# A graph network's edge sums: TensorE follows the gathers two groups on, and the ends of the walks are reordered

## The chip, the cores and the metric

The kernel runs on one core of one Trainium2 chip. The metric is the device time of one execution in microseconds (us), the median of several runs. PE is the engine of the matrix products (TensorE), DVE the vector engine, ACT the scalar engine, POOL the engine that issues the gathers here (GpSimd), SP the engine that issues plain transfers (SyncE).

## The reference

What is computed is a layernorm with ReLU, a batchnorm, and two graph convolutions, each of which sums the rows of a node's neighbours over 212,500 edges sorted by target node. N = 12500 nodes, D = 256 features, all float32.

```python
def _gin_conv(x, src, dst, n, W1, b1, gamma, beta, W2, b2):
    agg = jax.ops.segment_sum(x[src], dst, num_segments=n)
    h = x + agg
    h = jax.nn.relu(_batchnorm(h @ W1 + b1, gamma, beta))
    return jax.nn.relu(h @ W2 + b2)
...
h = jnp.maximum(_layernorm(x), 0.0)
h = _batchnorm(h, g0, b0)
h = _gin_conv(h, src, dst, n, W1a, b1a, g1, bt1, W1b, b1b)
h = jax.nn.relu(h)
h = _gin_conv(h, src, dst, n, W2a, b2a, g2, bt2, W2b, b2b)
return x + jax.nn.relu(h)
```

## The kernel before, in words

**Stages.** The program runs a setup, then for each of the two layers a walk over the edges and a dense stage over the 98 blocks of 128 nodes. The first layer's table of rows in HBM (`node_rows`) holds the layernorm's result, the second layer's the first's output.

**Groups.** The edges are cut into groups of 1024, each of 8 tiles of 128 edges: NG = 208 groups, of which the first NGR = 197 hold all edges as the input draws them. The groups 197 to 207 (85 gathers) serve only a general path for other inputs, which this input doesn't take. For them `mark_rest` (DVE, L1145 to L1149) adds a large number to their indices ahead of the walk of layer 0, so that their gathers at L521, which are issued with a check of bounds, move nothing. They are issued at and behind the end of a walk: PE hands out their places one by one as groups 193 to 196 are done, and the rest at L701.

**POOL** (`gather`, L503 to L527) issues one indirect DMA for each tile, 128 rows of 1 KB, into a ring of R = 4 slots of 8 tiles, with a semaphore for each tile (`tile_landed`). Ahead of the first tile of group g it waits until PE has summed group g-4, which had the slot before (`groups_done`, L513).

**SP and ACT.** In 60 groups of each layer (`SP_GROUPS`: 9, 12, 15, 18, 21, and then 33, 36, ... 195) POOL gathers 7 tiles only. The 128 rows of the eighth are fetched one by one, 64 by SP (L416) and 64 by ACT, into one of two buffers of their own (`sp_rows`); SP waits at L411 or its like until the group that had the buffer before is done.

**PE** (`sum_tiles`, L589, called by `sum_group`, L615) waits for each tile and multiplies it with a 0/1 matrix that DVE has placed (L1050, for group g+2 behind the add of g). Between two tiles stands a product that nobody reads (L612, `fill`), which keeps PE at work. With the last tile it raises `groups_done`. Then come the products of the blocks whose sums are whole: two transposes of a block (L639, L641), and the first matrix of the layer (`first_product`, L654, L658).

**DVE** (`walk`, L1156 on) adds each group's sums into `acc` (`add_group`, L1167), takes the transposed block over for PE (`take_sum`, L1175 to L1180), keeps PE's products (`keep_z`, L1187) and measures them for the batchnorm (L1004). `sum_early` (L1195 to L1206) aggregates the statistics of the first BN_EARLY = 94 blocks; it stands between the walk's loop and its last group.

**The last group.** Group 196's sum carries the work of the blocks before it between its tiles (L687): ahead of tile 1 the transposes, ahead of tiles 2 and 4 the first products, which wait for DVE's `take_sum`.

**Dense stage.** For each block PE multiplies (L743), DVE adds the bias and clamps (L1292, L1296), and SP stores to the table. POOL issues the rest of the 85 gathers beside it.

Whatever order the engines have among themselves is that of the code: each engine's instructions run in the order written, and semaphores tie them.

## Time and profile before

| | |
|---|---|
| median of 3 runs | 6008.17 us (6004.63 to 6020.76) |
| profiled execution, its time | 6022.68 us |
| profiled execution, its span | 6020.9 us |
| mean granted clock of PE | 0.781 |
| PE busy | 3727.5 us (62%) |
| POOL busy | 3076.9 us (51%), 3202 gathers of 954 ns |
| DVE busy | 1474.9 us (24%) |
| ACT busy | 302.1 us (5%) |
| PE's products of tiles (L609) | 6064, 2031.4 us |
| PE's fills (L612) | 5166, 1714.8 us |
| DMA, mean | 81 GB/s |

No engine is busy for more than two thirds of the span, so shares of busy time don't tell what sets it. One reads it from the chain of waits, and then from the timelines of one stretch: a timeline's row has its start, its length, the engine, the line, the operation with what it writes and reads, a count of like instructions run together, and in brackets the idle time just before with what ended it. "issue" there is time in which the engine waited for nothing that the profile shows, "remote" an end that comes from another engine without a name. The layers' walks last from about 90 to 2867 us and from about 3044 to 5836 us of the span.

### The profile page before, as it was taken

The page shows a single profiled execution, that of the slowest core. Times are in us where ns is not written, and L with a number is a line of the kernel's source. Part 1 is how long each engine was busy: PE and PEld are TensorE (multiplying, and loading weights), DVE is VectorE, ACT ScalarE, POOL GpSimd, SP SyncE. Part 2 cuts the span into 40 slices and gives each one's busy share as a digit, 9 for nine tenths or more (in the row PEclk, how much of TensorE's full clock was granted, in tenths as well). Part 3 has the DMA queues.
Part 4 walks back from the last instruction along what each step waited for, and adds up shares of the span by engine and source line. Part 5 has one row for each costly group of instructions (what it writes and reads, how often), then busy time and mean ns, then how long its engine had stood idle before and what let it go on. Part 6 is the DMA issues. An engine that isn't in the chain of part 4 may idle for free.

```text
span 6020.9 us, 72565 instructions
## 1 busy us (share of the span) xinstructions
PE 3727.5 (62%) x15086; PEld 2985.5 (50%) x15086; DVE 1474.9 (24%) x3331; ACT 302.1 (5%) x708; POOL 3076.9 (51%) x3227
## 2 busy tenths in 40 slices
PE   2767765666666666666567675655656565565655
PEld 2546553455555555455345564444545454454544
DVE  6622332121211212112322221111111111111125
ACT  4200000000000000000322000000000000000004
POOL 4656555555454545454456655454545455454552
PEclk8878876777787778777678887777777777777877
DMA  7233222222222222222133332222222222222215
GB/s 239 81 87 90 80 77 73 75 73 75 71 77 71 76 70 75 70 75 56 50 108 89 87 86 75 71 76 69 74 71 76 70 73 75 69 74 69 77 48 159
DMA packets 253783, 487.35 MB, mean 81 GB/s; under 512 B 76269, under 2 KB 155497, under 8 KB 253331
## 3 DMA queue, kind: packets, MB, share of 16 engines
q0 software_dynamic: 153696, 397.70, 23.1%
q1 hardware_dynamic: 83708, 77.02, 4.2%
q10 hardware_dynamic: 15927, 7.90, 0.5%
q14 instruction: 327, 2.68, 0.1%
q8 instruction: 125, 2.05, 0.1%
HBM read 466.05 MB, written 38.49 MB: 84 GB/s over the span
## 4 chain that ended last, share of the span: by engine, by line
SPq 53%; issue 35%; PE 5%; another core or an unknown queue 3%; DVE 1%; DMA 1%; ACT 1%; POOL 0%; DVEq 0%
SPq L416 46%; SPq L411 7%; PE agg_ps L609 2%; PE mm_ps L743 2%; PE set_ps L612 1%; ACT acc L780 1%; DMA rows<-in_x 1%; DVE work L1292 0%; PE mm_ps L654 0%; DMA work<-node_rows 0%; DVE acc L1298 0%; PE mm_ps L658 0%; DMA acc<-in_x 0%; POOL rows L521 0%
## 5 line engine op out<-in xcount | busy, mean ns | idle before, releaser
L521 POOL DMA_INDIRECT rows<-node_rows,edge_ints x3202 | 3056.2, 954 | 2790.7 <-PE agg_ps L609 1285.9
L609 PE MATMUL agg_ps<-rows,onehot 128*128 128x257 f32 (+1 forms) x6064 | 2031.4, 421 | 207.7 <-issue 197.6
L612 PE MATMUL set_ps<-bias_b,ident 128*128 128x256 f32 x5166 | 1714.8, 413 | 153.7 <-issue 152.2
L609 PEld LDWEIGHTS agg_ps<-rows,onehot 128*128 128x128 f32 x6064 | 1246.5, 212 | 480.6 <-issue 293.8
L612 PEld LDWEIGHTS set_ps<-bias_b,ident 128*128 128x128 f32 x5166 | 1087.3, 211 | 384.2 <-issue 206.8
L1167 DVE SCALAR_TENSOR_TENSOR acc<-agg_ps,in_first,acc 128x257 f32 (+1 forms) x394 | 190.9, 485 | 4137.2 <-remote 2087.2
L609 PE MATMUL agg_ps<-work,onehot 128*128 128x257 f32 (+1 forms) x240 | 140.3, 685 | 1571.6 <-DMA work<-node_rows 1569.2
L609 PEld LDWEIGHTS agg_ps<-work,onehot 128*128 128x128 f32 x240 | 59.1, 301 | 1625.2 <-DMA work<-node_rows 1621.6
L1050 DVE TENSOR_TENSOR onehot<-dst_all,lane_ps 128x1024 f32<-128x1024 f32 x394 | 476.9, 1211 | 1.5 <-issue 1.5
L654 PE MATMUL mm_ps<-work,w_a 128*128 128x128 f32 x1568 | 295.5, 331 | 53.4 <-issue 28.8
L654 PEld LDWEIGHTS mm_ps<-work,w_a 128*128 128x128 f32 x1568 | 268.6, 236 | 95.0 <-issue 40.9
L743 PE MATMUL mm_ps<-w_b,work 128*128 128x256 f32 x784 | 199.6, 416 | 153.3 <-issue 93.4
L793 ACT ACTIVATE bn_root<-bn_var 128x2 f32<-128x2 f32 x3 | 0.6, 203 | 5330.3 <-DVE bn_var L1026 2684.1
L743 PEld LDWEIGHTS mm_ps<-w_b,work 128*128 128x128 f32 x784 | 150.4, 208 | 202.1 <-issue 141.5
L1167 DVE SCALAR_TENSOR_TENSOR acc<-agg_ps,in_second,acc 128x257 f32 (+1 forms) x394 | 187.6, 476 | 0.0
L853 ACT ACTIVATE work<-acc,bn_shift,bn_scale 128x128 f32<-128x128 f32 x392 | 167.8, 485 | 162.7 <-remote 123.9
L1187 DVE TENSOR_SCALAR acc<-mm_ps,vec 128x128 f32<-128x128 f32 x392 | 118.6, 344 | 115.1 <-remote 68.0
L1292 DVE TENSOR_TENSOR work<-mm_ps,bias_b 128x256 f32<-128x256 f32 x196 | 83.2, 424 | 181.1 <-remote 126.4
L658 PE MATMUL mm_ps<-degree_row,shift_row 1*128 1x128 f32 x392 | 115.4, 381 | 0.0
L1004 DVE BATCH_NORM_STATS2 bn_stats<-acc 128x6 f32<-128x128 f32 x392 | 93.0, 279 | 7.4 <-issue 7.4
L639 PE MATMUL tr_ps<-ident,acc 128*128 128x128 f32 x392 | 89.7, 317 | 7.3 <-issue 5.0
L836 ACT ACTIVATE acc<-acc,self_scale 128x257 f32<-128x257 f32 (+1 forms) x196 | 79.3, 494 | 195.4 <-issue 155.3
(162 smaller groups left out, 831.4 us busy)
## 6 DMA issues: line engine op xcount, KB each, us to landing
work<-node_rows SPq DMA_DIRECT2D x7680, 1.0 KB
work<-node_rows ACTq DMA_DIRECT2D x7680, 1.0 KB
rows<-node_rows,edge_ints POOLq DMA_INDIRECT x3202
node_rows<-acc SPq DMA_DIRECT2D x27, 896.0 KB
acc<-in_x SPq DMA_DIRECT2D x13, 896.0 KB, 11.7
rows<-in_x SPq DMA_DIRECT2D x13, 896.0 KB
out<-acc SPq DMA_DIRECT2D x13, 896.0 KB
acc<-in_x SPq DMA_DIRECT2D x1, 768.0 KB
```

The costliest lines, as they stand in the source:

```text
L411: _, found = nc.values_load_multi_w_load_instructions(sp_src[g % P:g % P + 1, g // P, at_lane:at_lane + SP_AT], engines=(mybir.EngineType. ...
L416: sp.dma_start(sp_bytes[lane:lane + 1, n % SP_BUFS, 0:ROW_BYTES], table_bytes[layer][0:1, bass.ds(at_byte, ROW_BYTES)]).then_inc(row_lande ...
L521: pool.indirect_dma_start(tile_of(slot, j, D), None, tables[layer][:, :], bass.IndirectOffsetOnAxis(src_all[:, g * G + j:g * G + j + 1], 0 ...
L609: mm = pe.matmul(to, lanes_of[:, t, :], at_tile, start=(t == 0), stop=(t == FILLED[g] - 1))
L612: pe.matmul(set_ps[:, 0:D], ident[:, :], bias_b[layer][:, :], start=True, stop=True)
L654: mm = pe.matmul(to, w_a[layer][:, k, o * P:(o + 1) * P], feat_major[:, par, k, :], start=(o == 0 and k == 0), stop=(last and k == KC - 1 ...
L658: mm = pe.matmul(to, shift_row[0:1, o * P:(o + 1) * P], degree_row[0:1, par, :], start=False, stop=last, skip_group_check=True)
L743: mm = pe.matmul(mm_ps[b % 2][:, 0:D], feat_major[:, b % CH, k, :], w_b[layer][:, k, :], start=(k == 0), stop=(k == KC - 1))
L853: ins = act.activation(feat_major[:, b % CH, k, :], half_block(b, k), ACT.Relu, bias=bn_shift[:, k:k + 1], scale=bn_scale[:, k:k + 1])
L1050: dve.tensor_tensor(onehot[:, g % 2, :, :], dst_all[:, g * G:(g + 1) * G].unsqueeze(2).to_broadcast([P, G, P]), lane_ps[:, 0:P].unsqueeze( ...
L1167: dve.scalar_tensor_tensor(to, agg_ps[g % 2][:, 0:width], lanes[:, g:g + 1], to, ALU.mult, ALU.add).then_inc(sums_added, 1)
L1187: ins = dve.tensor_scalar(half_block(b, k), mm_ps[b % 2][:, k * P:(k + 1) * P], vec[:, 2 + 3 * layer, k:k + 1], None, ALU.add)
```

## The change

1. **BEHIND.** Ahead of tile t of group g PE also waits until tile t of group g+2 has landed (of group g+1 for g from 185 to 190, of none after that). The wait is left out where that group has no such gathered tile.
2. **Fills.** The last group's sum has no fills.
3. **sum_early.** BN_EARLY is 92 in place of 94, and the aggregation stands in the loop behind group 193 in place of behind the loop.
4. **mark_rest.** The mark on the groups 197 to 207 is made behind `begin_walk(1)` in place of ahead of `walk(0)`, and their gathers have the check of bounds and the wait for the mark in layer 1 alone. In layer 0 they read rows of the table.
5. In the general path a wait is moved, which doesn't run with this input.

```diff
@@ -86,6 +86,9 @@
 TILES = [G - 1 if g in SP_GROUPS else FILLED[g] for g in range(NG)]
 
 
+BEHIND = [2 if g < NGR - 12 else 1 if g < NGR - 6 else 0 for g in range(NGR)]
+
+
 PAIR_GROUPS = 5
 PAIRS_AT = [range(NPAIR * g // PAIR_GROUPS, NPAIR * (g + 1) // PAIR_GROUPS) for g in range(PAIR_GROUPS)]
 
@@ -95,7 +98,7 @@
 PREP_AT = [{i + PAIR_GROUPS - 1: i for i in range(PREP_STAGES)}, {2 * i + 40: i for i in range(PREP_STAGES)}]
 
 
-BN_EARLY = NB - 4
+BN_EARLY = NB - 6
 
 LAST_PIECES = [(0, 3), (3, 5), (5, 6), (6, 7)]
 
@@ -105,7 +108,7 @@
 
 assert NB % (2 * CH) == 0 and TAIL < GE and NG < NC_G * P
 assert E - N + FIRST_NODE + NODE_TOL <= NGR * GE and STEP + 2 * REACH < 2 ** SHIFTS
-assert BLOCKS_REACHED[SP_GROUPS[2]] <= SELF_FIRST and BLOCK_END[BN_EARLY - 1] + 4 < NGR and len(BLOCKS_AFTER[NGR - 1]) == 2 and max(len(x) for x in BLOCKS_AFTER[:NGR - 1]) == 1
+assert BLOCKS_REACHED[SP_GROUPS[2]] <= SELF_FIRST and BLOCK_END[BN_EARLY - 1] + 4 <= NGR - 4 and len(BLOCKS_AFTER[NGR - 1]) == 2 and max(len(x) for x in BLOCKS_AFTER[:NGR - 1]) == 1
 assert max(PREP_AT[0]) < PLAIN - R and max(PREP_AT[1]) < P - R
 
 F32 = mybir.dt.float32
@@ -507,7 +510,7 @@
                     slot, before = SLOT[g], SLOT_BEFORE[g]
                     if layer == 0 and g in (PLAIN, P):
                         pool.wait_ge(src_plain, 1 if g == PLAIN else 2)
-                    if layer == 0 and g == NGR:
+                    if layer == 1 and g == NGR:
                         pool.wait_ge(rest_marked, 1)
                     if before is not None:
                         pool.wait_ge(groups_done, layer * NG + before + 1)
@@ -517,7 +520,8 @@
                         elif before is None and layer and slot >= R - 2:
                             pool.wait_ge(tile_landed[slot][j], last_landed(0, slot, j))
 
-                        limits = dict(bounds_check=NPAD - 1, oob_is_err=False) if g >= NGR else {}
+
+                        limits = dict(bounds_check=NPAD - 1, oob_is_err=False) if layer == 1 and g >= NGR else {}
                         pool.indirect_dma_start(
                             tile_of(slot, j, D), None, tables[layer][:, :],
                             bass.IndirectOffsetOnAxis(src_all[:, g * G + j:g * G + j + 1], 0), **limits
@@ -586,11 +590,13 @@
             def walk(layer):
                 width = D + 1 if layer == 0 else D
 
-                def sum_tiles(to, lanes_of, g, later=None, beside=(), fill=False):
+                def sum_tiles(to, lanes_of, g, later=None, beside=(), fill=False, behind=0):
 
                     for t in range(FILLED[g]):
                         if t in beside:
                             beside[t]()
+                        if behind and t < TILES[g + behind]:
+                            pe.wait_ge(tile_landed[SLOT[g + behind]][t], landed(layer, g + behind, t))
                         if t < TILES[g]:
                             at_tile = tile_of(SLOT[g], t, width)
                             count = landed(layer, g, t)
@@ -616,7 +622,7 @@
 
                     pe.wait_ge(onehot_ready, layer * NGR + g + 1)
                     sum_tiles(agg_ps[g % 2][:, 0:width], onehot[:, g % 2, :, :], g, beside=beside,
-                              fill=not (layer == 0 and g in SET_TAKEN)).then_inc(groups_done, 1)
+                              fill=g < NGR - 1 and not (layer == 0 and g in SET_TAKEN), behind=BEHIND[g]).then_inc(groups_done, 1)
 
                 def prep_product(c, i):
 
@@ -1146,6 +1152,9 @@
 
                 rest = src_all[:, NGR * G:NG * G]
                 dve.wait_ge(src_ready, 1)
+                for slot in range(R - 2, R):
+                    for j in range(G):
+                        dve.wait_ge(tile_landed[slot][j], last_landed(0, slot, j))
                 dve.tensor_scalar(rest, rest, beyond[:, 0:1], None, ALU.add).then_inc(rest_marked, 1)
 
             def begin_walk(layer):
@@ -1230,7 +1239,8 @@
                         blocks(keep_z, g - 2)
                         blocks(take_sum, g - 1)
                         blocks(measure_early, g - 4)
-                    sum_early()
+                        if g == NGR - 4:
+                            sum_early()
                     blocks(take_sum, NGR - 2)
                     blocks(keep_z, NGR - 3)
                     blocks(keep_z, NGR - 2)
@@ -1251,7 +1261,6 @@
                         dve.wait_ge(windows_loaded, 16 * WINDOW_DMAS[0])
                         dve.sem_inc(windows_free, 1)
                         dve.sem_inc(src_plain, NC_G)
-                        dve.wait_ge(windows_loaded, 16 * sum(WINDOW_DMAS))
                     with dve.Fori(0, NG) as g:
                         with dve.Fori(0, NB // 2) as i:
                             for j in range(2):
@@ -1268,6 +1277,8 @@
                                 to = acc[:, bass.ds((i * 2 + j) * DP, width)]
                                 dve.tensor_tensor(to, to, agg_ps[j][:, 0:width], ALU.add).then_inc(pairs_added, 1)
                     dve.wait_ge(pairs_added, (layer + 1) * NALL + 2)
+                    if layer == 0:
+                        dve.wait_ge(windows_loaded, 16 * sum(WINDOW_DMAS))
                     for b in range(NB):
                         take_sum(b)
                         keep_z(b)
@@ -1300,10 +1311,10 @@
 
             dve.wait_ge(walk_ready, 1)
             begin_walk(0)
-            mark_rest()
             walk(0)
             dense(0)
             begin_walk(1)
+            mark_rest()
             walk(1)
             dense(1)
```

What the change moves, at three places; the names in brackets are the semaphores that a row waits on.

PE in the middle of the walk of layer 0, group 103 (slot 3 of the ring; group 105, two on, has slot 1; `tile_landed3_1` is tile 1 of slot 3). Before:

```order
L609 MATMUL agg_ps<-rows,onehot 128x257 [waits tile_landed3_1]
L612 MATMUL set_ps<-bias_b,ident 128x256
L609 MATMUL agg_ps<-rows,onehot 128x257 [waits tile_landed3_2]
L612 MATMUL set_ps<-bias_b,ident 128x256
L609 MATMUL agg_ps<-rows,onehot 128x257 [waits tile_landed3_3]
```

And now:

```order
L615 MATMUL agg_ps<-rows,onehot 128x257 [waits tile_landed3_1,tile_landed1_1]
L618 MATMUL set_ps<-bias_b,ident 128x256
L615 MATMUL agg_ps<-rows,onehot 128x257 [waits tile_landed3_2,tile_landed1_2]
L618 MATMUL set_ps<-bias_b,ident 128x256
L615 MATMUL agg_ps<-rows,onehot 128x257 [waits tile_landed3_3,tile_landed1_3]
```

The rows stand as they did; each product of a tile has a second wait, on the same tile of the slot two groups on.

DVE at the end of the walk of layer 0, from the add of group 195 to that of group 196. Before:

```order
L1167 SCALAR_TENSOR_TENSOR acc<-agg_ps,in_second,acc 128x257
L1187 TENSOR_SCALAR acc<-mm_ps,vec 128x128 x2
L1004 BN_STATS bn_stats<-acc 128x6 x2
L1201 MEMSET bn_stats 128x2
L1203 BN_AGGR bn_stats<-bn_stats 128x2 x2
L1206 TENSOR_SCALAR bn_stats<-bn_stats 128x2
L1175 COPY degree_row<-tr_ps 1x128
L1177 TENSOR_SCALAR work<-tr_ps,bn_scale 128x128 x2
```

And now:

```order
L1176 SCALAR_TENSOR_TENSOR acc<-agg_ps,in_second,acc 128x257
L1196 TENSOR_SCALAR acc<-mm_ps,vec 128x128 x2
L1010 BN_STATS bn_stats<-acc 128x6 x2
L1184 COPY degree_row<-tr_ps 1x128
L1186 TENSOR_SCALAR work<-tr_ps,bn_scale 128x128 x2
```

The aggregation (L1201 to L1206, now L1210 to L1215) has gone from between the measures and the take-over for PE; it stands two groups ahead, behind the add of group 193.

PE in the last group of layer 1, group 196, from its tile 3 (slot 0 of the ring) to its last; `mm_ps` is where a block's first products go. Before:

```order
L609 MATMUL agg_ps<-rows,onehot 128x256 [waits tile_landed0_3]
L612 MATMUL set_ps<-bias_b,ident 128x256
L654 MATMUL mm_ps<-work,w_a 128x128 [waits z_kept,sum_taken]
L654 MATMUL mm_ps<-work,w_a 128x128 x3
L609 MATMUL agg_ps<-rows,onehot 128x256 [waits tile_landed0_4]
L612 MATMUL set_ps<-bias_b,ident 128x256
L609 MATMUL agg_ps<-rows,onehot 128x256 [waits tile_landed0_5]
L612 MATMUL set_ps<-bias_b,ident 128x256
L609 MATMUL agg_ps<-rows,onehot 128x256 [waits tile_landed0_6]
L612 MATMUL set_ps<-bias_b,ident 128x256
L609 MATMUL agg_ps<-rows,onehot 128x256 [waits tile_landed0_7]
```

And now:

```order
L615 MATMUL agg_ps<-rows,onehot 128x256 [waits tile_landed0_3]
L660 MATMUL mm_ps<-work,w_a 128x128 [waits z_kept,sum_taken]
L660 MATMUL mm_ps<-work,w_a 128x128 x3
L615 MATMUL agg_ps<-rows,onehot 128x256 [waits tile_landed0_4]
L615 MATMUL agg_ps<-rows,onehot 128x256 [waits tile_landed0_5]
L615 MATMUL agg_ps<-rows,onehot 128x256 [waits tile_landed0_6]
L615 MATMUL agg_ps<-rows,onehot 128x256 [waits tile_landed0_7]
```

The products that wait for `sum_taken` keep their place between the tiles 3 and 4; the fills are gone.

## Rows read from the trace of the kernel before

**Rows 1.** the page's part 4, the chain that ended last, by line: shares of the span.

```profile
SPq L416 46%; SPq L411 7%; PE agg_ps L609 2%; PE mm_ps L743 2%; PE set_ps L612 1%; ACT acc L780 1%; DMA rows<-in_x 1%; DVE work L1292 0%; PE mm_ps L654 0%; DMA work<-node_rows 0%; DVE acc L1298 0%; PE mm_ps L658 0%; DMA acc<-in_x 0%; POOL rows L521 0%
```

**Rows 2.** timeline of SP, 1515:1522 and 1545:1552: start, length, engine, line, operation, count.

```profile
1515.27 7.15 SPq L416 DMA_DIRECT2D work<-node_rows  x7
...
1545.10 7.11 SPq L416 DMA_DIRECT2D work<-node_rows  x22
```

**Rows 3.** timeline of DVE, 1500:1556; in brackets the idle time before and its releaser.

```profile
1511.52 0.49 DVE L1167 SCALAR_TENSOR_TENSOR acc<-agg_ps,in_first,acc 128x257 f32 x1 [14.62 <-PE agg_ps L609]
...
1523.44 0.49 DVE L1167 SCALAR_TENSOR_TENSOR acc<-agg_ps,in_first,acc 128x257 f32 x1 [9.22 <-remote]
...
1554.93 0.49 DVE L1167 SCALAR_TENSOR_TENSOR acc<-agg_ps,in_first,acc 128x257 f32 x1 [16.57 <-PE agg_ps L609]
```

**Rows 4.** timeline of PE, 1500:1556.

```profile
1512.25 1.23 PE L609 MATMUL agg_ps<-rows,onehot 128*128 128x257 f32 x2
...
1520.09 0.60 PE L609 MATMUL agg_ps<-rows,onehot 128*128 128x257 f32 x2
...
1522.53 0.70 PE L609 MATMUL agg_ps<-rows,onehot 128*128 128x257 f32 x2
...
1529.74 0.70 PE L609 MATMUL agg_ps<-rows,onehot 128*128 128x257 f32 x2
...
1553.56 1.23 PE L609 MATMUL agg_ps<-work,onehot 128*128 128x257 f32 x2 [13.43 <-DMA work<-node_rows]
```

**Rows 5.** timeline of POOL, 1490:1548.

```profile
1501.63 0.95 POOL L521 DMA_INDIRECT rows<-node_rows,edge_ints  x1 [0.30 <-issue]
...
1511.65 0.94 POOL L521 DMA_INDIRECT rows<-node_rows,edge_ints  x1 [9.08 <-PE agg_ps L609]
...
1520.39 0.95 POOL L521 DMA_INDIRECT rows<-node_rows,edge_ints  x1 [0.30 <-issue]
...
1523.58 0.94 POOL L521 DMA_INDIRECT rows<-node_rows,edge_ints  x1 [2.23 <-remote]
...
1535.69 0.94 POOL L521 DMA_INDIRECT rows<-node_rows,edge_ints  x1 [2.42 <-remote]
```

**Rows 6.** waits of SP's queue: us in total, times, longest.

```profile
SPq L411 <- PE agg_ps L609: 76.2, 14, 33.3
SPq L411 <- remote: 41.3, 2, 41.1
```

**Rows 7.** timelines of POOL, PE and DVE, start of layer 1, 3040:3092.

```profile
3044.13 0.96 POOL L521 DMA_INDIRECT rows<-node_rows,edge_ints  x1 [87.03 <-DMA node_rows<-acc]
...
3047.05 1.19 PE L609 MATMUL agg_ps<-rows,onehot 128*128 128x256 f32 x2 [5.96 <-DMA rows<-node_rows,edge_ints]
...
3089.51 0.48 DVE L1167 SCALAR_TENSOR_TENSOR acc<-agg_ps,in_first,acc 128x256 f32 x1 [44.81 <-PE agg_ps L609]
```

**Rows 8.** timelines of DVE and PE, end of layer 1's walk, 5812:5836.

```profile
5820.37 2.69 DVE L1203 BATCH_NORM_AGGREGATE bn_stats<-bn_stats 128x2 f32<-128x564 f32 x1
...
5826.21 1.64 PE L654 MATMUL mm_ps<-work,w_a 128*128 128x128 f32 x8 [2.88 <-DVE work L1180]
...
5829.34 0.99 PE L609 MATMUL agg_ps<-rows,onehot 128*128 128x256 f32 x2
...
5830.17 0.59 PE L612 MATMUL set_ps<-bias_b,ident 128*128 128x256 f32 x2
...
5830.60 0.59 PE L609 MATMUL agg_ps<-rows,onehot 128*128 128x256 f32 x2
...
5832.21 0.48 DVE L1167 SCALAR_TENSOR_TENSOR acc<-agg_ps,in_first,acc 128x256 f32 x1 [3.71 <-PE agg_ps L609]
```

**Rows 9.** timeline of PE, end of layer 0's walk, 2850:2868.

```profile
2857.49 0.71 PE L654 MATMUL mm_ps<-work,w_a 128*128 128x128 f32 x4 [1.25 <-DVE work L1177]
```

**Rows 10.** timelines of DVE and POOL, dense stage of layer 0, 2900:2968.

```profile
2920.46 0.42 DVE L1292 TENSOR_TENSOR work<-mm_ps,bias_b 128x256 f32<-128x256 f32 x1 [10.45 <-issue]
...
2956.10 1.00 POOL L521 DMA_INDIRECT rows<-node_rows,edge_ints  x1 [0.30 <-issue]
```

## The prediction

> **What bounds the kernel now.** I start from the chain of waits. Nearly half of the span, 46%, is SP's queue at L416 and 7% is L411 [rows 1]: there SP issues the single-row fetches (64 for each group of `SP_GROUPS`) or waits to; no other line has over 2%. The timeline of SP says why that is slow: in 7.15 us in which POOL issues gathers SP gets 7 rows out, in 7.11 us in which POOL is idle it gets 22 [rows 2]. So SP's rate is set by how long POOL is busy.
>
> The timelines of DVE, PE and POOL then show one period of three groups. The add that follows a group with a fetched tile comes at 1511.52 and again at 1554.93 [rows 3], so a period is 43.4 us; 60 groups of each layer have such a tile. In it PE sums group 103 from 1512.25, group 104 from 1522.53, group 105 from 1529.74, and then stands for 13.43 us, until the fetched rows of 105 have landed [rows 4]. POOL issues 106 from 1511.65 to 1520.39, 107 from 1523.58, 108 from 1535.69 [rows 5]: bursts of up to 8 gathers, 1.25 us each, at 12 us distance, of which 2.23 us are a pause. And one thing more: PE's last tile of 103 starts at 1520.09 and takes 0.60 [rows 4], yet DVE's add of it starts only at 1523.44, after 9.22 us idle [rows 3], and POOL's next burst 0.14 us later [rows 5]. The burst ended at 1520.39 + 0.95 = 1521.34. So what PE signals while POOL is in a burst acts only 2.1 us after the burst, for DVE and for POOL alike, and a PE that ends later within the burst costs nothing.
>
> Where no group has a fetched tile (22 to 32, and 0 to 8), POOL's 12 us a group bound the walk, and SP waits there at L411: 76.2 + 41.3 = 117.5 us in both layers together [rows 6].
>
> **The change, part by part.** The profiled execution took 6022.7 us, 14.5 above the median of the runs, 6008.2. I make the sum against the first and take the 14.5 off at the end.
>
> *The wait on tile t of group g+2.* How long a gather takes to land: the first of layer 1 is issued at 3044.13, and PE, which waited for it, starts at 3047.05 [rows 7], so 2.9 us. In the period: the last gather of group 105 is issued at 1501.63 [rows 5], landed at 1504.5, and PE(103) starts 7.7 us after that [rows 4]. The first gather of 106, issued 1511.65, has landed at 1514.6; PE(104) begins at 1522.53, 7.9 us later. The first of 107, issued 1523.58, has landed at 1526.5; PE(105) begins at 1529.74, 3.2 us later. PE and POOL both take near 8 to 10 us for a group, so the distance holds to the last tile. The wait is met before PE comes to it, three times in each period: 0 us. The cover is those 3.2 to 7.9 us; were it gone, PE(105) still has the 13.43 us ahead of the fetched rows. Behind the waiting matmul stand the fills and the products of the blocks, which nobody waits for in that idle time.
>
> At a layer's start the wait does bind, as four groups are gathered in one burst. In layer 1 PE(0) starts at 3047.05; with the change its tiles follow group 2's gathers, 16 gathers or 20 us later. The last gather of group 2 is the 24th (3044.13 + 23 x 1.25 = 3072.9), that of group 3 the 32nd (3082.9); with 2.9 for landing and 0.7 for the product PE(0) ends at 3076.5 and PE(1) at 3086.5. DVE's add of group 0 comes only at 3089.51, after 44.81 us idle [rows 7], since the burst hides the signal: both are in time. I put down +1 for layer 1 and +2 for layer 0, where PE also has the layernorm's transposes in these groups (no row prices how these get in each other's way); the ends are 0 and +20 each, with all of the shift uncovered, and the first is nearer, by the 44.81 us of cover.
>
> Two waits where one was: no row shows a second wait's cost. Below 0 it can't be, as it only adds work; above, the nearest row is the 0.30 us that POOL takes from one issue to the next [rows 5]: 2.4 us a group, 7.2 a period, again under the 13.43 us. I take 0.
>
> *The end of the walk of layer 1.* Two aggregations of 2.69 us each, as the first at 5820.37 has it, lie ahead of the take-over for which PE's products stand until 5826.21, 2.88 us [rows 8]. Moved two groups ahead they fall into DVE's idle time, and the products could come 5.3 us sooner, but for the three tiles ahead of them, which PE begins only as the aggregation did: -4.7. Three of the last group's seven fills stand behind these products; a step of PE is 0.83 us where the clock is low (5829.34 to 5830.17) and 0.43 where it is high (5830.17 to 5830.60) [rows 8]: -1.3 to -2.5, and I take -2.3, since a PE that has just stood is at the low one. The other four go where PE waits for DVE: 0. Group 196's add (5832.21 [rows 8]) then comes at about 5825: -7, between -4 (the clock stays low for the tiles) and -8. Nothing lies beside it; all of it is on the path.
>
> *The end of layer 0.* There the products stand only 1.25 us [rows 9], and gathers of group 198 that now fetch real rows stand beside it, so that the signal of PE's transposes may come late: -6 to +4; -1.
>
> *The gathers of groups 197 to 207 in layer 0.* 85 gathers fetch 11 MB that nobody reads, mostly beside the dense stage. DVE gets one block in 11.2 us there, 10.45 of them idle [rows 10], because POOL's 69 gathers behind the walk hide PE's signals. An out-of-bounds gather takes 1.00 us there [rows 10], one within bounds 0.95 [rows 5]: 69 x 0.05 = 3.4 us less of burst, and four blocks fewer done ahead of its end, which cost about as much afterwards: 0. The ends are -4, and +15 if the 11 MB slow the stage's stores by a sixth of those 90 us; before, these gathers move nothing, so no row shows it, and the first is nearer, as the stage waits for signals and not for stores. The mark moves to layer 1's start, where DVE idles 44.81 us: 0. One later fetch of layer 0 that waits for a shifted group: +1.
>
> Sum: +2 +1 +1 -1 -7 = **-4**: 6018.7 against the profiled 6022.7, **6004** against the runs.
>
> **Against it, a rule.** PE's clock first, as rows show it: steps of 0.83 and 0.43 us [rows 8] are the two levels, 1.2 and 2.4 GHz, and the products just behind the stand of 13.43 us take 1.23 us where others take 0.70 [rows 4]. The Trainium skill, "TensorE: Matmul & The Clock Gate", section "HAM oscillation — how this bites in real kernels", tells of a kernel whose matmuls are broken up by waits for transfers and which falls back to the lower clock each time; by it a PE that is paced by landings, as the change has it, would cost what rival C gives. The trace agrees that the clock is low behind a stand; where the new wait is met beforehand, as above, there is no new stand.
>
> **Rivals.**
> A (faster). PE's later end falls into POOL's pause instead of into its burst, acts at once, and the pause of 2.23 us goes. 12 groups a layer where POOL bounds: 24 x 2.2 = 53 us, well inside the 117.5 that SP waits there: 6018.7 - 53 - 14.5 = 5951. For it: PE's end is only 0.7 us ahead of the burst's end (1520.7 against 1521.3). Against: the pause also stands where PE had long been done.
> B (slower). The new wait puts PE's end past the burst and its pause, so POOL's next burst starts later by one to three us. It decides once PE's last tile ends over 2.7 us later than now in the groups where POOL bounds; with 2.2 us in 24 groups: 6018.7 + 53 - 14.5 = 6057. For it: there PE has no idle 13 us, and a landing comes 2.9 us after its issue. Against: it waits on group g+2, and the burst that hides its end is that of g+3.
> C (slower). PE stays at the low clock. A period has 23 gathered tiles and 20 fills, 43 x 0.83 = 36 us, with 8 for the blocks' products and 2 for the row tile 46 us, against 43.4: 2.6 x 108 periods (54 a layer from group 33 to 195) = 281, so 6285.
> D (no change that can be told). The 11 MB hold the dense stage of layer 0 by the +15 above: 6019.
>
> **How the numbers follow.** Forecast 76%, A 10%, B 8%, C 1%, D 5%. About 0.3%, 18 us, can be told from no change: 5990 to 6026. Forecast and D are within it save at their edges: 3% of them fall below, 2% above. Faster 0.13, same 0.76, slower 0.11. The range: below, all terms at their low ends (-1 -5 -2 -1 -1 -4 = -14 from the sum) and a quarter of A's 53 us, 5976; above, one start of a layer uncovered (+18) and half of D's 15, 6030. Outside lie A, B and C, 19%, each of them but for its edge.
>
> **What would show it right or wrong.** Right: a period still of 43.4 us, with 13 us of stand before the fetched rows; PE waiting on gathers only in groups 0 and 1; the 2.88 us gone and group 196's add about 7 us sooner after the last fetched rows of the walk. Wrong: a period other than 43.4; bursts at 10 us distance (A) or over 13 (B) between groups 22 and 32; a granted clock below that of before in the middle of the walk (C); a dense stage of layer 0 longer by over 5 us (D).

## The result, and the profile after

The changed kernel takes **6073.9 us** in the median (6061.8 to 6084.6, 8 runs), beside 6006.0 us of the kernel before in the same comparison: ratio **1.011**, 95% interval 1.0095 to 1.0124. That is 68 us slower, above the range of 5976 to 6030 and against the direction. The profiled execution has a span of 6080.6 us, 59.7 over the 6020.9 of before, so what is sought is some 60 us.

Two lines of the page after, its first and the chain by line, which answers to [rows 1]:

```profile
span 6080.6 us, 74988 instructions
...
SPq L419 45%; SPq L414 7%; PE agg_ps L615 2%; PE mm_ps L749 2%; POOL rows L525 1%; PE set_ps L618 1%; ACT acc L786 1%; DMA rows<-in_x 0%; DVE bn_stats L1010 0%; PE mm_ps L660 0%; DVE work L1303 0%; ACT work L859 0%; DVE acc L1309 0%; PE mm_ps L664 0%
```

The chain is as it was: SP's issuing of single rows (L419, was L416) at 45% of a longer span. No line with a share of over 0% is new, PE's products of tiles are at 2% as before, and the granted clock is 0.782 (0.781). But the first line counts 74988 instructions where before had 72565: 2423 more. The last groups' 14 fills went (56 instructions, as a fill stands in the trace as two products and two weight loads) and 85 register moves of POOL; 8 waits came on DVE, and **2556 wait instructions on PE**: 2556 + 8 - 56 - 85 = 2423. A product carries one wait itself; what it waits for beyond that stands in an instruction of its own. The list of PE's instructions ahead of the prediction writes the second wait on the product's own row, which hides that.

DVE's adds behind groups 102 to 105 and behind group 180, which answer to [rows 3], of after:

```profile
1522.28 0.49 DVE L1176 SCALAR_TENSOR_TENSOR acc<-agg_ps,in_first,acc 128x257 f32 x1 [17.16 <-PE agg_ps L615]
...
1534.12 0.49 DVE L1176 SCALAR_TENSOR_TENSOR acc<-agg_ps,in_first,acc 128x257 f32 x1 [9.13 <-remote]
...
1546.16 0.49 DVE L1176 SCALAR_TENSOR_TENSOR acc<-agg_ps,in_first,acc 128x257 f32 x1 [9.12 <-remote]
...
2670.52 0.49 DVE L1176 SCALAR_TENSOR_TENSOR acc<-agg_ps,in_first,acc 128x257 f32 x1 [17.84 <-PE agg_ps L615]
```

and of before, the add behind group 180:

```profile
2640.11 0.49 DVE L1167 SCALAR_TENSOR_TENSOR acc<-agg_ps,in_first,acc 128x257 f32 x1 [15.80 <-PE agg_ps L609]
```

From group 102 to group 180 there are 26 periods. Before: (2640.11 - 1511.52 [rows 3]) / 26 = 43.41 us. After: (2670.52 - 1522.28) / 26 = 44.16 us. A period is 0.75 us longer in the mean, and the distance between the two kernels grows with the number of periods. By the adds it is 1.8 us at group 60 of layer 0, 33.6 at group 190, 36.9 at group 22 of layer 1 and 62.3 at its group 190. What follows takes 2.6 off.

POOL's bursts of the same period, which answer to [rows 5]:

```profile
1522.41 0.95 POOL L525 DMA_INDIRECT rows<-node_rows,edge_ints  x1 [11.61 <-PE agg_ps L615]
...
1534.25 0.95 POOL L525 DMA_INDIRECT rows<-node_rows,edge_ints  x1 [2.12 <-remote]
...
1546.29 0.95 POOL L525 DMA_INDIRECT rows<-node_rows,edge_ints  x1 [2.32 <-remote]
```

They come 12 us apart with pauses of 2.12 and 2.32 us, as before. The time is added to the long pause, 11.61 us here. Over 41 periods of layer 0 (groups 60 to 183) the long pause is 11.59 us in the mean, before 10.94: that is 0.65 of the 0.7 us. In the long pause POOL waits for the group whose last rows SP fetches. So SP gets its 64 rows out later, though its own instructions are the same and POOL's bursts are as long as before (27.9 us a period in both).

PE's waits, after (us in total, times, longest), and the same line of before:

```profile
PE agg_ps L615 <- DMA work<-node_rows: 1591.4, 108, 22.4
...
PE agg_ps L615 <- DMA rows<-node_rows,edge_ints: 42.0, 34, 25.9
```

```profile
PE agg_ps L609 <- DMA work<-node_rows: 1569.2, 108, 27.3
```

PE waits for gathers 42.0 us in all (before 6.7), 25.9 of them in one wait; for the fetched rows 22 us longer than before. Most of the new waits are met beforehand, as forecast, but not all: of the wait instructions on PE 110 last over 0.1 us (before none), 176 us together. One at the start of layer 1 lasts 20.1 us, and 60 fall in the middle of the walks (900 to 2700 and 3800 to 5550 us), the longest of these 2.7 us. Whether they cost the walk anything is asked below, in e11.

### The profile page after: what moved, and what is told of

It is laid out like the page before. It is cut to its first block, busy times and chain, and to the rows that moved or that the text cites. A ratio compares the mean times of both kernels' runs of the same rounds, so it can differ in the third digit from the quotient of the medians.

```text
span 6080.6 us, 74988 instructions
## 1 busy us (share of the span) xinstructions
PE 3749.5 (62%) x15058; PEld 2959.2 (49%) x15058; DVE 1474.3 (24%) x3331; ACT 302.4 (5%) x708; POOL 3080.6 (51%) x3227
## 4 chain that ended last, share of the span: by engine, by line
SPq 52%; issue 34%; PE 6%; another core or an unknown queue 3%; DVE 2%; POOL 1%; ACT 1%; DMA 1%; DVEq 0%; PEld 0%
SPq L419 45%; SPq L414 7%; PE agg_ps L615 2%; PE mm_ps L749 2%; POOL rows L525 1%; PE set_ps L618 1%; ACT acc L786 1%; DMA rows<-in_x 0%; DVE bn_stats L1010 0%; PE mm_ps L660 0%; DVE work L1303 0%; ACT work L859 0%; DVE acc L1309 0%; PE mm_ps L664 0%
## 5 line engine op out<-in xcount | busy, mean ns | idle before, releaser
L615 PE MATMUL agg_ps<-rows,onehot 128*128 128x257 f32 (+1 forms) x6064 | 2052.0, 425 | 251.5 <-issue 202.5
L615 PEld LDWEIGHTS agg_ps<-rows,onehot 128*128 128x128 f32 x6064 | 1233.9, 212 | 599.4 <-issue 332.7
```

The costliest lines, as they stand in the source:

```text
L615: mm = pe.matmul(to, lanes_of[:, t, :], at_tile, start=(t == 0), stop=(t == FILLED[g] - 1))
```

## The experiments

Three theories: each added wait instruction costs SP something while POOL is in a burst (**W**); PE's being paced by later landings costs it (**P**); the moved ends with their real gathers do (**E**). All ratios below are to the kernel before on the same chip.

### Part by part (e1, e2)

e1 keeps the ends and sets `BEHIND` to 0 throughout; e2 has the waits and the old ends.

```diff
-BEHIND = [2 if g < NGR - 12 else 1 if g < NGR - 6 else 0 for g in range(NGR)]
+BEHIND = [0 for g in range(NGR)]
```

> Only the ends of the change, no wait on later groups. Theory W (each further wait instruction on PE takes something from SP's issuing of single rows while POOL is in a burst): the waits are gone, so the period goes back to 43.4 us, ratio to before 0.998 to 1.000 (about 6000). Theory P (PE's later sums, that is the pacing itself, slow SP): the same here, 0.998 to 1.000. Theory E (the moved ends, the real gathers above all, cost it): 1.008 to 1.011.

> Only the wait on tile t of group g+2, the ends as before. W and P: ratio 1.010 to 1.012 (about 6070), SP's mean step within POOL's bursts 0.93 to 0.95 us against 0.89 before. E: 1.000.

e1: **1.0003** (0.9990 to 1.0017). e2: **1.0121** (1.0102 to 1.0140). The loss is in the waits; E falls. The ends alone show no gain, though -8 (-7 and -1) was forecast for them; the interval allows 6 us at most.

### Waits that hold nothing (e3), and one wait a group (e4)

```diff
+                        if behind and t < TILES[g - 1]:
+                            pe.wait_ge(tile_landed[SLOT[g - 1]][t], landed(layer, g - 1, t))
```

> The kernel before with one further wait for each tile, on the same tile of the group before, which PE has already waited for: as many wait instructions as in the change, none of which can hold PE. W: ratio 1.010 to 1.012, SP's step within bursts as in the change. P and E: 0.998 to 1.002.

e4 has the change's wait at the last tile alone:

```diff
+                        if behind and t == min(TILES[g], TILES[g + behind]) - 1:
+                            pe.wait_ge(tile_landed[SLOT[g + behind]][t], landed(layer, g + behind, t))
```

> The kernel before with the wait on group g+2 at one tile of a group alone, the last: the end of a group is paced as in the change, with an eighth of the wait instructions. W: ratio 1.001 to 1.002 (68 us / 8 = 8.5 us). P: 1.010 to 1.012. E: 1.000.

e3: **1.0105** (1.0088 to 1.0122). Waits on what PE has long waited for cost as much as those of the change. e4: **1.0021** (1.0007 to 1.0036), just above W's 1.001 to 1.002 and far from P. So it is the instructions, not what they wait for.

### The pacing without the instructions (e11)

The wait for tile t of group g+2 is given to the fill that stands ahead of tile t and has no wait of its own yet (tile 0's goes into the instruction that already holds the wait for the group's placing; 25 groups of layer 0, which have no fills, go without):

```diff
                         if fill and t < FILLED[g] - 1:
+                            if behind and t + 1 < TILES[g + behind]:
+                                pe.wait_ge(tile_landed[SLOT[g + behind]][t + 1], landed(layer, g + behind, t + 1))
                             pe.matmul(set_ps[:, 0:D], ident[:, :], bias_b[layer][:, :], start=True, stop=True)
```

> The wait on tile t of group g+2 as in the change, ends as before, but carried by the fill ahead of tile t, so that no wait instruction is added: the pacing of the change alone. W: ratio 0.999 to 1.002. P: 1.008 to 1.012.

**0.9999** (0.9988 to 1.0011), with 72565 instructions, as many as before. In this trace, too, 111 wait instructions of PE last over 0.1 us, 154 us together. PE paced as in the change costs nothing that can be measured. P falls.

### Number of waits or number of instructions, and which engine (e6, e7)

e6 puts two met waits at each tile, e7 seven or eight of them on DVE behind the work of each group:

```diff
+                            if t:
+                                pe.wait_ge(tile_landed[SLOT[g - 1]][t - 1], landed(layer, g - 1, t - 1))
```

```diff
+                        for t in range(TILES[g]):
+                            dve.wait_ge(tile_landed[SLOT[g]][t], landed(layer, g, t))
```

> The kernel before with two further waits for each tile, both met beforehand (some 4800 wait instructions in place of 2544). W: twice the cost of the first, ratio 1.018 to 1.024, SP's step within bursts near 0.98. Rival (the program's layout or one wait a tile as such, not their number): 1.009 to 1.012 as with one.

> The kernel before with about 3000 further waits, all met beforehand, on DVE, 7 or 8 behind the work of each group, none on PE. Theory S-any (any engine's semaphore instructions take from SP in a burst): ratio 1.008 to 1.014. Theory S-PE (PE's alone): 0.998 to 1.003, unless DVE itself ends a wait later.

e6: **1.0108** (1.0091 to 1.0125), against the 1.018 to 1.024 that I had written down for W. But its page counts 75109 instructions, and so does e3's: one wait instruction holds two waits, so that e6 has twice the waits and the same 2544 instructions. The doubling of waits did not double the instructions; what it shows is that the price goes by instructions and not by waits. e7: **1.0084** (1.0067 to 1.0100) with 1450 instructions on DVE (74015 - 72565). Wait instructions on DVE cost too, no less each than those on PE.

### Inside and outside of POOL's bursts (e8, e9)

e8 gathers a period's met waits ahead of the fetched tile, behind a wait for the last gather of POOL's last burst. e9 gives that wait to a product that nobody reads, so that the order is fixed:

```diff
                             at_tile = sp_rows[:, buf, 0:width]
+                            if idle:
+                                pe.wait_ge(tile_landed[SLOT[g + 3]][G - 2], landed(layer, g + 3, G - 2))
+                                pe.matmul(set_ps[:, 0:D], ident[:, :], bias_b[layer][:, :], start=True, stop=True)
+                                for h in range(g - 3, g):
+                                    for j in range(TILES[h]):
+                                        pe.wait_ge(tile_landed[SLOT[h]][j], landed(layer, h, j))
```

> The kernel before with as many met waits on PE as the change has, but all of a period together, ahead of the fetched tile, behind a wait for the last gather of POOL's last burst: PE runs them where POOL is idle. Theory B (a wait instruction costs SP only within POOL's bursts): 0.998 to 1.003, SP's step within bursts 0.89. Rival (each costs SP wherever it runs): 1.008 to 1.012.

> As e8, but PE first stands in a product that nobody reads until the last gather of POOL's last burst has landed, and runs the period's met waits behind it, so that they fall outside POOL's bursts for certain. Theory B (a wait instruction costs only where it runs inside a burst): ratio 0.999 to 1.001. Rival (wherever it runs, and e8's 1.0028 is the price of its 1274 instructions): 1.002 to 1.004 again.

e8: **1.0028** (1.0016 to 1.0041), at the upper edge of theory B's range and below its rival's. In its trace most of the 1274 instructions still run inside a burst, since the order in which they wait was not fixed. e9, with 1224 of them: **0.9977** (0.9968 to 0.9986). No cost, even a small gain, which I had not expected and which no run here explains. The stand of PE that e9 adds was not run without the wait instructions, so a price of theirs outside of bursts that the gain hides is not excluded. The length of the program as such is not what costs: e9 has 1632 instructions more than the kernel before. Its waits of PE, by what ended them:

```profile
PE agg_ps L615 <- DMA work<-node_rows: 737.3, 104, 28.4
PE set_ps L607 <- DMA rows<-node_rows,edge_ints: 683.9, 100, 9.0
```

The fill at L607 waits for gathers 683.9 us in 100 periods; with the 737.3 us left for the fetched rows that is about PE's stand of before, cut in two; the wait instructions come behind it, while POOL is idle.

### Taking instructions away (e10)

The rule should work downwards too. e10 removes wait instructions that the kernel before has: a fill moves ahead of tile 0 and carries the wait for the group's placing, one fill more carries that for a block's kept products, waits that earlier ones imply go, and DVE waits for its own last add at the register load.

```diff
+                    if fill:
+                        pe.matmul(set_ps[:, 0:D], ident[:, :], bias_b[layer][:, :], start=True, stop=True)
                     for t in range(FILLED[g]):
...
-                    dve.wait_ge(sums_added, 2 * (layer * NGR + g))
-                    dve.wait_ge(self_added, layer * NB + BLOCKS_REACHED[g])
+                    dve.wait_ge(sums_added, 2 * (layer * NGR + g))
+                    if g == 0 or BLOCKS_REACHED[g] > BLOCKS_REACHED[g - 1]:
+                        dve.wait_ge(self_added, layer * NB + BLOCKS_REACHED[g])
+                    col = dve.value_load(at(group_col, g), min_val=0, max_val=(NB - 1) * DP)
```

> The kernel before with fewer wait instructions than it has, all order kept: on PE the wait for a group's placing is carried by a fill that moves ahead of tile 0, that for a block's kept products by one fill more, and waits that earlier ones imply are left out; on DVE the wait for its own last add stands ahead of the register load. Some 700 fewer on PE, some 300 on DVE. W (each takes 25 to 35 ns from SP's rows): 25 to 30 us less, ratio 0.994 to 0.997. Rival (only added instructions cost, by the program's layout or length): 1.000.

**0.9941** (0.9926 to 0.9957): 730 fewer on PE, 202 fewer on DVE, 173 fills more, 31 us less. The granted clock is higher than before (0.790), but so it is in e11 (0.795), which gains nothing.

### One table for all of them

From the traces, layer 0, 900 to 2700 us: the wait instructions of PE and DVE that begin inside a burst of POOL, per period; how many of a period's 64 rows SP issues inside bursts; the mean step from one row issue of SP to the next, inside bursts and outside of them (steps under 2 us); the mean period, from PE's last tile of one group with fetched rows to that of the next.

| kernel | wait instructions added | in bursts, per period | rows in bursts, per period | SP's step in bursts, us | outside, us | period, us | ratio |
|---|---|---|---|---|---|---|---|
| e10, fewer | -932 | 1.7 | 34.6 | 0.761 | 0.379 | 43.01 | 0.994 |
| e9, outside | +1224 | 7.0 | 34.2 | 0.777 | 0.377 | 43.21 | 0.998 |
| e11, on fills | 0 | 7.0 | 34.0 | 0.780 | 0.373 | 43.27 | 1.000 |
| before | 0 | 7.0 | 33.4 | 0.783 | 0.365 | 43.45 | 1 |
| e4, one a group | +382 | 8.8 | 32.6 | 0.793 | 0.361 | 43.75 | 1.002 |
| e8, together | +1274 | 16.1 | 33.2 | 0.803 | 0.369 | 43.60 | 1.003 |
| e3, met | +2544 | 17.9 | 31.6 | 0.807 | 0.362 | 43.98 | 1.011 |
| e6, met twice | +2544 | 18.0 | 31.4 | 0.827 | 0.366 | 44.06 | 1.011 |
| after | +2556 | 17.7 | 31.6 | 0.812 | 0.367 | 44.16 | 1.011 |
| e7, on DVE | +1450 | 17.5 | 31.4 | 0.833 | 0.362 | 44.14 | 1.008 |

The traces come from several chips, on which the kernel before took 6011 us (e3, e4), 6006 us (e6, e7, e8) and 5998 us (e9, e10, e11), so a difference of 0.2 us in the period between two such groups tells nothing; e9 and e10 are best read against e11.

Outside of bursts SP's step does not follow the number of waits. Inside it rises with it, loosely, from 0.761 to 0.833. The number of rows says more: those of the 64 that don't come out in the bursts are issued in the pauses, at some 0.37 us each. Before, 33.4 come out in the bursts, after, 31.6, and 1.8 x 0.37 = 0.7 us is what the period grew by. Down the table the period follows this column to within 0.2 us.

An added wait instruction that runs inside a burst costs the walk (44.16 - 43.45) / (17.7 - 7.0) = 0.066 us in layer 0; in layer 1, where from 3800 to 5700 us the period goes from 43.80 to 44.22 and the number from 6.3 to 17.5, 0.04 us. That is not one fixed price: e8 has 9.1 more of them in bursts and loses 0.2 rows. They run some twelve in a row at the start of the third burst; but e7's run up to four in a row at the start of bursts and cost as much as the change's, so what makes e8's cheap stays open.

### PE without fills (e5)

e5 asks whether any instruction of PE costs SP. It leaves out the fills, which nothing reads.

```diff
-                              fill=not (layer == 0 and g in SET_TAKEN)).then_inc(groups_done, 1)
+                              fill=False).then_inc(groups_done, 1)
```

> The kernel before without any of PE's fills (5166 products of PE that nobody reads, two instructions each). Theory I (any further instruction of PE costs SP's issuing in a burst): the period falls, by far more than the waits cost, ratio under 0.99. Theory S (only semaphore instructions do): SP's step within bursts stays at 0.89, and PE, at its lower clock, is hidden by its 13 us of stand: 0.995 to 1.005. If the clock decides: 1.01 and more.

**1.0408** (1.0391 to 1.0426). The page's first line and the granted clock:

```profile
span 6257.9 us, 62233 instructions
...
core 0: 6257.9 us, clock 0.672
```

10332 instructions fewer, and SP gains nothing inside a burst: in the first 8 us of a period's first burst it issues 12.6 rows, where before it issues 12.9, after 12.3 and in e10 13.2. Products and weight loads are not what costs. The expectation gives a ratio over 1.01 to the clock, but PE is not late: it stands 2375 us for the fetched rows, before 1569. The period grew to 45.61 us for another reason. POOL's bursts of one period:

```profile
1616.65 0.94 POOL L521 DMA_INDIRECT rows<-node_rows,edge_ints  x1 [14.15 <-PE agg_ps L609]
...
1628.56 0.94 POOL L521 DMA_INDIRECT rows<-node_rows,edge_ints  x1 [2.23 <-remote]
...
1661.95 0.94 POOL L521 DMA_INDIRECT rows<-node_rows,edge_ints  x1 [14.95 <-PE agg_ps L609]
```

PE, which has fewer products to run, ends a group at 1629.60, 1.0 us into POOL's burst, and DVE's add follows at 1631.07; the third burst follows the second without a pause, and there is one short pause a period where before had two (1.93 in the mean). SP issues a row each 0.36 us in the pauses, and ever fewer as a burst goes on (5.8 in the first 2 us of a period's first burst, 1.0 in 2 us behind its first 8). So only 27.1 rows come out in bursts that before gave 33.4, and 6.3 x 0.36 = 2.3 us is about what the period grew by, 2.2. Rival A saw only a gain in a pause that goes; where rows are fetched, which is most of the walk, it is a loss by this reading, which was not tried with the pause alone. The clock fell to 0.672 of full speed, that is more time at the lower of its two levels; the Trainium skill, "TensorE: Matmul & The Clock Gate", section "HAM oscillation — how this bites in real kernels", tells of matmuls broken up by waits for transfers that fall back to it, and this trace, with 2375 us of such waits, agrees. The changed kernel, whose stands are near those of before (1591 us), kept 0.782.

### Where the gain of the ends went (e12, e15, e16)

In e1 group 196's add comes 6.0 us sooner after group 190's in layer 1 than before (74.4 against 80.4 us; in the other kernels with the old ends and fills, e2 to e4 and e6 to e11, it is 77.7 to 80.2), near the forecast, and yet nothing is left. The changed kernel, with 71.2 us, shows why. DVE behind the walk of layer 1, PE's last products there, and POOL:

```profile
5885.32 0.48 DVE L1176 SCALAR_TENSOR_TENSOR acc<-agg_ps,in_first,acc 128x256 f32 x1 [1.22 <-issue]
...
5894.20 0.61 DVE L1196 TENSOR_SCALAR acc<-mm_ps,vec 128x128 f32<-128x128 f32 x2 [5.26 <-issue]
...
5906.91 0.61 DVE L1196 TENSOR_SCALAR acc<-mm_ps,vec 128x128 f32<-128x128 f32 x2 [12.10 <-remote]
```

```profile
5887.21 2.16 PE L660 MATMUL mm_ps<-work,w_a 128*128 128x128 f32 x16 [0.30 <-DVE work L1189]
```

```profile
5879.07 1.00 POOL L525 DMA_INDIRECT rows<-node_rows,edge_ints  x1 [8.31 <-PE agg_ps L615]
...
5880.38 1.00 POOL L525 DMA_INDIRECT rows<-node_rows,edge_ints  x1 [0.30 <-issue]
```

Of before, the same places:

```profile
5836.18 0.61 DVE L1187 TENSOR_SCALAR acc<-mm_ps,vec 128x128 f32<-128x128 f32 x2 [0.28 <-PE mm_ps L654]
```

```profile
5834.09 2.05 PE L654 MATMUL mm_ps<-work,w_a 128*128 128x128 f32 x16 [0.30 <-DVE work L1180]
```

```profile
5835.29 0.99 POOL L521 DMA_INDIRECT rows<-node_rows,edge_ints  x1 [6.80 <-PEq L701]
```

Before, POOL's gathers of the groups behind the walk begin at 5835.29, while PE's last products run, and DVE takes the last of these at 5836.18, 0.04 us after PE's end. After, the walk ends so soon that POOL is still in the burst that began at 5879.07 and goes on without a pause. PE's last products end at 5889.37, and DVE, idle for 5.26 and then for 12.10 us, takes them only at 5894.20 and 5906.91. Earlier in the same burst PE's signals act at once: group 196's last product ends at 5885.17, and DVE's add begins at 5885.32. The batchnorm's figures (the reciprocal at L875, was L869) come 26.5 us behind group 196's add, before 11.1. The rest of that burst is over sooner, so part is given back in the dense stage: from that add to the end of the span it is 195.3 us, before 188.7.

To test it, e12 issues the 85 gathers of the groups 197 to 207 in the general path alone; e15 adds the change's ends to that, and e16 is e12 again beside it.

```diff
-                for g in range(NG):
+                for g in range(NGR):
+                    gather_group(g)
+                if layer == 0:
+                    pool.wait_ge(rest_marked, 1)
+                with pool.If(pool.value_load(is_general[0:1, 0:1], min_val=0, max_val=1) == 1):
+                    for g in range(NGR, NG):
+                        gather_group(g)
```

> The kernel before with the 85 gathers of the groups 197 to 207 in the general path alone, so that POOL is idle in both dense stages. If POOL's burst is what holds DVE there at one block in 11 us (theory H), each dense stage loses some 60 to 85 us: ratio 0.972 to 0.982. If the stores to the table or the reads of x bound these stages (rival): 0.992 to 1.000.

> The change's ends (no fills in the last group, the aggregation moved), without its waits and without the gathers of the groups 197 to 207. If those gathers took back what the ends give (theory H): 5 to 9 us below the same kernel with the old ends, e16, and in layer 1 the batchnorm's figures come within 12 us of group 196's add. If the ends give nothing by themselves: level with e16 within 3 us.

> e12 once more on the same chip as e15, for the comparison with it: ratio 0.972 to 0.976.

e12: **0.9738** (0.9722 to 0.9754). The 90 us behind layer 0's walk, with the columns of time, then busy us and count of PE, its weight loads, DVE, ACT and POOL, clock, DMA share and GB/s. e12:

```profile
2854.00:2944.00 90.00, 81.63 (x373) 64.90 (x374) 67.27 (x198) 77.04 (x183) 0.00 (x0) 0.94 0.33 114
```

before, the 90 us and what follows:

```profile
2867.00:2957.00 90.00, 23.68 (x66) 15.34 (x64) 11.45 (x39) 14.15 (x35) 68.73 (x69) 0.56 0.06 11
2957.00:3043.00 86.00, 77.91 (x344) 61.84 (x344) 63.81 (x177) 69.91 (x162) 0.10 (x1) 0.93 0.40 139
```

after, the same:

```profile
2900.00:2990.00 90.00, 24.89 (x60) 16.16 (x59) 10.65 (x36) 13.38 (x33) 64.93 (x69) 0.54 0.38 111
2990.00:3075.00 85.00, 78.15 (x348) 62.10 (x348) 64.55 (x179) 70.76 (x164) 0.00 (x0) 0.94 0.41 140
```

With POOL silent the 90 us hold nearly all of the dense stage, 81.63 us of PE; before, POOL's 69 gathers leave 23.68 us of PE in them and the work follows later. The dense stage of layer 0 takes 85.0 us from its first block to its last, before 161.8. Before against after also shows that the 11 MB of real reads cost nothing there: 111 GB/s in place of 11, and the stage takes 158.5 us.

e16: **0.9752** (0.9727 to 0.9776), e15: **0.9735** (0.9714 to 0.9757). The medians are 15 us apart, more than was expected, but the intervals overlap, so by the times it is not settled; the one trace of each is what tells. In e15 group 196's add comes 67.3 us after group 190's in layer 1, in e16 75.4, and the batchnorm's figures 11.0 and 11.3 us behind it. DVE's last takes in e15:

```profile
5602.76 0.48 DVE L1186 SCALAR_TENSOR_TENSOR acc<-agg_ps,in_first,acc 128x256 f32 x1 [1.22 <-PE agg_ps L628]
...
5605.85 0.61 DVE L1206 TENSOR_SCALAR acc<-mm_ps,vec 128x128 f32<-128x128 f32 x2
...
5606.75 0.61 DVE L1206 TENSOR_SCALAR acc<-mm_ps,vec 128x128 f32<-128x128 f32 x2 [0.28 <-PE mm_ps L673]
```

The takes that stood 5.26 and 12.10 us in the changed kernel come within 4 us of the add. What the ends give (8.1 us in these traces) is kept once the gathers are gone.

### Both costs taken out (e13)

> e10 and e12 together: fewer wait instructions, and no gathers of the groups 197 to 207 in this input's path. If the two causes are apart (one acts in the walks, the other in the dense stages): ratio 0.9738 x 0.9941 = 0.968, between 0.966 and 0.970. If the shorter dense stages or the moved waits take from one another: 0.971 to 0.974.

e13 is e10 with e12's edit. **0.9673** (0.9648 to 0.9698): 5697.3 us beside 5902.8 of the kernel before on that chip. 0.9738 x 0.9941 is 0.968, so the two add up, and e13 is faster than both kernels by the means that the change's failure pointed to.

## Why the prediction was wrong, point by point

- **"Two waits where one was: ... I take 0" is the step that failed.** Its price was sought on PE, with an upper end of 0.30 us a tile, and found covered by PE's stand of 13.43 us [rows 4]. On PE it is covered: such an instruction takes 0.05 us there. What was not asked is whom else an instruction touches: SP's queue, which the rows had named as the bound [rows 1, 2], issues 1.8 rows fewer a period inside POOL's bursts, and the walk loses 0.04 to 0.07 us for each wait instruction that runs there. 2556 of them cost the 68 us, 27 ns each over all.
- **The wait on group g+2 is met beforehand, "three times in each period": right in its price of 0, not everywhere in fact.** The period of the rows was read for all; elsewhere in the walks some waits held PE, 110 of them for 176 us, where the sign of being right was waits in the groups 0 and 1 alone. They fell into PE's stand; the pacing alone is 0.9999 (e11).
- **The starts of the layers, +2 and +1: covered, and smaller than put down.** Group 0's add in layer 1 comes 45.6 us behind the first gather, before 45.4; in layer 0 it comes at 132.1 us of the span, before 132.4. The cover held.
- **The end of layer 1, -7: the gain was there, "nothing lies beside it; all of it is on the path" was not so.** The add came 6.0 us sooner in e1 and 9.2 in the change, and POOL's gathers behind the walk hid PE's last signals for longer, which took 6.6 of the 9.2 back. The prediction had this rule from [rows 3, 5] and had used it for the dense stage, not for the end of the walk.
- **The end of layer 0, -1: inside its bounds,** 80.0 to 75.9 us from group 190's add to group 196's in e1, 78.3 in the change; there the batchnorm's figures then come 15.1 us behind that add, before 11.9.
- **The real gathers, 0: right.** Dense stage of layer 0 161.8 us before, 162.3 in e1, 158.5 in the change.
- **Rivals.** B's time of 6057 is near 6074, but its mechanism is not what happened, and that it is near is luck: where POOL bounds the walk the bursts kept their 12 us, and the groups 22 to 28 show no loss in layer 0 and 0.9 us in layer 1. A did not come either, and e5 points to a loss that it left out. C did not come: the clock is 0.782. D did not come. None of the rivals priced an instruction by what it does to another engine.

## What to carry to other kernels

Start from the bound, here one queue that issues small transfers while POOL gathers, and ask of every added instruction, however well hidden on its own engine, what it does to that bound. A further wait on an instruction that has one is an instruction of its own: give it to one that has none yet, or leave out what earlier waits imply. And a gain ahead of a burst of gathers can be lost again where the signals that follow it fall into the burst.

## What was not expected of the hardware

- Wait instructions slow the issue of SP's single-row transfers while POOL is in a burst: of a period's 64 rows 34.6 come out in the bursts with 1.7 of them there (e10; e11, on the same chip, has 34.0 with 7.0), 31.6 with 17.7 (after; before has 33.4 with 7.0), and 31.4 where the added ones are on DVE (e7); products and weight loads do not (e5). Outside of bursts no such effect was seen (e9). By what path they meet was not found.
- One such instruction holds two waits (e3 and e6 have the same number).
- Signals of PE act late while POOL goes on issuing, also for gathers that move nothing: in e12, without them, the dense stage of layer 0 takes 85.0 us in place of 161.8. Early in a burst they act at once: before, in the burst that begins at 2867.53, DVE takes the products that PE ends at 2880.98 and 2881.93 at 2881.01 and 2881.96, but that which PE ends at 2882.79 only at 2889.60.
- e9, with PE standing in a fill until POOL is idle, is 0.2% faster than the kernel before. Why stays open.
